# Two layer norms added to the residual stream in one VectorE instruction a tile, with their shifts kept for later

## The chip, the cores and the metric

One Trainium2 chip, all eight of its cores. Each core runs the same program on its own data, without exchange with the others. The time is the device time of one execution as the slowest core gives it, in microseconds (us). The engines of a core are TensorE (PE; its weight loads PEld), VectorE (DVE), ScalarE (ACT), GpSimd (POOL) and SyncE (SP), which here only issues transfers.

## The reference

Two layers, each an attention and a feed-forward block, on x of 2 batch rows x 1024 tokens x 128 features. Every block is wrapped in two layer norms (without gain and bias) and added to the stream:

```python
x = x + _layernorm(_L0_attn_ref(_layernorm(x)))   # 16 heads of 64, softmax
x = x + _layernorm(_L0_ffn_ref(_layernorm(x)))    # sigmoid encoder, router, top 2 of 8 experts, decoder, norm with gain and bias
x = x + _layernorm(_L1_attn_ref(_layernorm(x)))   # 8 heads of 16, linear (no softmax)
x = x + _layernorm(_L1_ffn_ref(_layernorm(x)))    # router, top 2 of 8 experts, GELU, 128 to 512 to 128
```

`_layernorm(x)` is `(x - mean) / sqrt(var + 1e-5)` over the 128 features of a token. It doesn't change if one number is added to all features of a token.

## The kernel before

A core takes one batch row whole (1024 tokens) through the first layer and up to the linear attention's sums over tokens, and its own 256 tokens (the first two tiles of its copy) from there on. Tokens lie on partitions in 8 tiles of 128 tokens x 128 features; `m.x` is the stream, `m.y` the attention's output. Behind attention the 8 tiles are worked in two halves of 4 tiles (512 tokens), `p` = 0 and 1.

Every engine has a program of its own, written out by hand in `behind_attention`; there is no scheduler. An engine goes through its instructions in the written order, and semaphores (`wait_ge`) hold it until another has done its part. `ch.link` makes VectorE wait for its own last instruction.

A norm takes four steps. VectorE gathers statistics (`stats`, lines 1009 and 1012: mean and variance to `mv`). ScalarE takes the square root (`root`, line 1020). VectorE inverts it (`inverse`, line 1027) and makes `shift = -mean * rstd` (`factors`, line 1032). Then both engines apply: VectorE subtracts and scales two tiles of a half (`apply`, line 1039), ScalarE the other two (`apply_scalar`, line 1048, which needs the shift).

Two norms are added to the stream of all 8 tiles. The one behind attention (the first place): `y_apply` puts the normed `m.y` into `post`, `add_y` (line 1730) adds `post` to `m.x`, 128x512 a half. The one behind the first feed-forward block (the second place): `again_apply` norms `post` into `decoded`, `add_ffn` (line 1812) adds that to `m.x`. Right behind each, `x_stats` and `x_apply` norm the new stream for the next block. ScalarE's part is followed in its program by casts of weights at the first place. After the second place comes the gram product (`add_gram`, line 1415) over all 8 tiles, then the linear attention; from then on only the core's own two tiles of `m.x` are used.

TensorE has warm-up matmuls between its products (`keep_warm`, line 81): 128x512 products whose result nobody reads, in groups of a fixed number with waits between them. At the first place they are groups of 9, 13, 5 and 4, then `turn_x(0)` (transposes, line 1295), 2 more, `turn_x(1)`. The 22 of the first two groups have a wait for ScalarE's first `post_scalar` between them, the 5 wait for the square root of the new stream's first half, the 4 for that of the second. At the second place there are 19, then 9, 8 and 5, and the 8 wait for `again_scalar`.

The last stage is a loop over 8 experts (lines 1889 to 1901): per expert VectorE multiplies the output by its gate (`part1`) and adds it up (`mixed1`); TensorE's next but one expert waits for `part1`. The last norm is added to the own tiles and stored.

Of the kernel before, what the change touches and what calls it, by code (L numbers as in the profile page):

```python
# [18 lines left out]
ALU = mybir.AluOpType  # L19
# [4 lines left out]
P = 128  # L24
# [7 lines left out]
OWN = 256  # L32
# [1114 lines left out]
def behind_attention(nc, m, s):  # L1147


    with ExitStack() as ctx:  # L1150
        def sb(name, shape, dt=F32):
            return ctx.enter_context(nc.sbuf_tensor(name, shape, dt))
# [52 lines left out]
        g1 = gating_buffers(sb, "g1", OWN_TILES)  # L1205
        gates1_T = sb("gates1_T", [EXPERTS, OWN])

# [7 lines left out]
        def list_of(a, tiles=TILES):  # L1215
            return [a[:, t, 0:P] for t in range(tiles)]
# [75 lines left out]
        def _(pe):  # L1292
# [207 lines left out]
            keep_warm(nc, m, C[0], 9)  # L1500
            pe.wait_ge(s["post_scalar"], 1)
            keep_warm(nc, m, C[0], 13)
# [45 lines left out]
            keep_warm(nc, m, C[0], 9)  # L1548
            pe.wait_ge(s["again_scalar"], 1)
            keep_warm(nc, m, C[0], 8)  # L1550
# [29 lines left out]
        def _(act):  # L1580
            norms = [Norms(nc, act, s, p, m.eps) for p in R2]

            def apply_half(p, src, out):
                return norms[p].apply_scalar(n[p], src, out, SCALAR_TILES)
# [51 lines left out]
            nc.scalar.copy(wo_T[:, :], D[1][:, 3 * P:4 * P]).then_inc(s["weights_T"], 1)  # L1636
            for p in R2:
                apply_half(p, list_of(half(m.y, p)), list_of(post[p])).then_inc(s["post_scalar"], 1)
            nc.scalar.copy(enc_hi[:, :], w.enc_raw[:, :])
# [29 lines left out]

            def again(p):  # L1670
                apply_half(p, list_of(post[p]), list_of(decoded[p])).then_inc(s["again_scalar"], 1)

            norms[0].root(n[0], TILES)
            norms[1].root(n[1], TILES)
            norms[1].apply_scalar(n[1], list_of(decoded[1]), list_of(post[1]), range(TILES)).then_inc(s["scaled_scalar"], 1)
            for p in R2:
                norms[p].root(n[p], TILES)
            for p in R2:
                again(p)
            for p in R2:  # L1680
# [14 lines left out]
            for k in range(STEPS1):  # L1695
                e, c = k // HC, k % HC
                act.wait_ge(s["hidden1_sum"], k + 1)
                wait(act, s["eout1"], k - HC + 1)
                nc.scalar.activation(hidden1[c][:, :], HID1[c][:, 0:OWN], ACT.Gelu, bias=w.b1[:, e, c:c + 1]
                                     ).then_inc(s["hidden1"], 1)  # L1700
                if k == 6:
                    act.wait_ge(s["gap1"], 1)

                    nc.scalar.activation(g1.gap[:, :], g1.gap[:, :], ACT.Tanh, scale=0.5).then_inc(s["tanh1"], 1)
                if k == 9:
                    act.wait_ge(s["gates1_turned"], 1)
                    nc.scalar.copy(gates1_T[:, :], A[1][0:EXPERTS, 0:OWN]).then_inc(s["gates1_T"], 1)
            norms[0].root(n[0], OWN_TILES)

        @block.vector  # L1710
        def _(dve):
# [12 lines left out]

            def y_apply(p):
                ch.link(apply_half(p, list_of(half(m.y, p)), list_of(post[p])))

            def add_y(p):
                dve.wait_ge(s["post_scalar"], p + 1)
                ch.link(nc.vector.tensor_tensor(half(m.x, p), half(m.x, p), post[p][:, :, :], ALU.add))  # L1730

# [74 lines left out]

            def again_apply(p):
                ch.link(apply_half(p, list_of(post[p]), list_of(decoded[p])))

            def add_ffn(p):  # L1810
                dve.wait_ge(s["again_scalar"], p + 1)
                ch.link(nc.vector.tensor_tensor(half(m.x, p), half(m.x, p), decoded[p][:, :, :], ALU.add))

            for p in R2:
# [3 lines left out]
                                  w.wo[:, :].rearrange("p (h d) -> p d h", h=HEADS1)).then_inc(s["wo_ordered"], 1)  # L1818
            for stage in (y_apply, add_y, x_stats):
                for p in R2:  # L1820
                    stage(p)
# [30 lines left out]
            again_stats(1)  # L1852
            for stage in (again_apply, add_ffn, x_stats, x_apply):
                for p in R2:
                    stage(p)
# [36 lines left out]
            for e in range(EXPERTS):  # L1892
# [5 lines left out]
                if e == 0:  # L1898
                    dve.wait_ge(s["bias1"], 1)
                old = by_tile(B[1], OWN_TILES) if e == 0 else mixed1[:, :, :]  # L1900
                ch.link(nc.vector.tensor_tensor(mixed1[:, :, :], old, part1[:, :, :], ALU.add))
# [23 lines left out]
mx_free mx_full neg_max_ready normalised pair_loaded q_lead raw_ready scores_ready sum_cols_ready v_copied v_made  # L1925
w_hi_ready w_out_loaded w_split weighed wv_hi_ready wv_split y_added again_scalar expert_out gate_rows gates_hi gates_lo hidden_sum outs scaled_scalar select gated attended
bias1 condensed cont_hi cont_lo dec_bias decode_sum decoded encoded eout1 ffn_dve gap gap1 gates gates1 gates1_T
gates1_turned gates_turned gk gk_made gram gram_sum hidden1 hidden1_sum logits logits1 mix mix_made mixed ones_behind
part1 post_scalar q_sum qT routed router rows rows_made spikes spikes2 split spread stored tanh1 two_rows vk vk_made
w1_hi w1_split w2_loaded w_hi weights weights_T weights_turned wo_ordered x1T x1T_hi x1T_lo x1_turned x2_turned xT2  # L1930
# [55 lines left out]
```

## Time and profile before

| | us |
|---|---|
| median of 3 runs | 500.62 |
| lowest, highest | 500.46, 502.05 |
| profiled execution, its own time | 500.56 |
| its span, slowest core (core 0) | 498.8 |
| spans of the eight cores | 493.4 to 498.8 |

Busy on core 0: TensorE 472.1 us (95%), VectorE 281.0 (56%), ScalarE 265.0 (53%), GpSimd 316.8 (64%), weight loads 247.9 (50%). Most of the span is the first attention, up to about 376 us; the stages behind it take the last 120 us. TensorE's busy share contains the warm-up matmuls, so it doesn't tell whether TensorE has work. "Granted clock" is the share of 2.4 GHz that TensorE gets: the records show 1.0 or 0.5, and means over a stretch lie between.

In a timeline row stand the start, the duration, the engine, the line of the kernel, the operation and its tiles, and in brackets how long the engine was idle before it and what ended that. A row of several instructions (x4) gives the time from the first one's start to the last one's end.

### The profile page before, as it was taken

To read this page: it belongs to the slowest core of one execution; us is meant where nothing else is said; L and a number is where in the kernel's file an instruction comes from. 1 tells how busy PE (TensorE), PEld (TensorE's weight loads), DVE (VectorE), ACT (ScalarE), POOL (GpSimd) and SP (SyncE) were. 2 spreads that over 40 slices of the span, in tenths; PEclk is the share of its full clock that TensorE was granted. 3 is DMA by queue.
4 is the path that set the end of the run, shared out by engine and by line. 5 is a ranking of instruction groups with operands and counts; after the bars stand their busy time and mean duration, and the time that the engine had idled before them with its cause. 6 is when DMAs were issued, how large, how long until landed. Compare 5 with 4: busy or idle time off the path is not lost. (4 is left out here: it accounts for less than half of the span.)

```text
span 498.8 us, 7368 instructions; the slowest of 8 cores (493.4 to 498.8 us)
## 1 busy us (share of the span) xinstructions
PE 472.1 (95%) x2733; PEld 247.9 (50%) x2733; DVE 281.0 (56%) x520; ACT 265.0 (53%) x407; POOL 316.8 (64%) x183
## 2 busy tenths in 40 slices
PE   6799999999999999999999999999999999968995
PEld 2454454545454544445545444444553454525795
DVE  6565565655557565655645656655347445592533
ACT  3866556554654655555555555545335764442554
POOL 3548786878778988888897979798743735000000
PEclk9999999999999999999999999999898989998999
DMA  3200010201100010132101001000005700000000
GB/s 98 50 13 1 2 30 5 59 1 33 28 17 23 12 30 2 32 66 17 33 17 19 23 2 34 2 21 23 1 0 147 193 0 1 1 0 1 1 3 11
DMA packets 31576, 13.07 MB, mean 26 GB/s; under 512 B 17450, under 2 KB 28468, under 8 KB 31540
## 3 DMA queue, kind: packets, MB, share of 16 engines
q1 hardware_dynamic: 31540, 12.60, 10.9%
q8 instruction: 22, 0.36, 0.3%
q14 instruction: 14, 0.11, 0.1%
HBM read 12.34 MB, written 0.19 MB: 25 GB/s over the span
## 5 line engine op out<-in xcount | busy, mean ns | idle before, releaser
L993 POOL TENSOR_TENSOR key_sum<-key_sum,probs 128x1024 f32<-128x1024 f32 (+1 forms) x96 | 223.6, 2329 | 46.0 <-ACT probs L634 37.3
L778 DVE TENSOR_REDUCE maxima<-mx 128x2 f32<-128x1024 f32 x120 | 146.9, 1224 | 118.3 <-PE mx L337 118.2
L634 ACT ACTIVATE probs<-scores 128x1024 f32<-128x1024 f32 x128 | 124.4, 1023 | 77.7 <-PE scores L382 65.5
L403 PE MATMUL pv<-probs,v 128*64 128x512 f32 x512 | 125.3, 611 | 0.0
L337 PE MATMUL mx<-ka,q_hi 64*128 64x512 f32 x248 | 63.3, 506 | 1.7 <-ACT ka L590 1.2
L403 PEld LDWEIGHTS pv<-probs,v 128*64 128x64 f32 x512 | 31.4, 137 | 55.5 <-issue 50.6
L382 PE MATMUL scores<-q_hi,kd_hi 64*128 64x512 f32 x256 | 54.3, 419 | 0.0
L382 PE MATMUL scores<-q_hi,kd_lo 64*128 64x512 f32 x256 | 50.8, 391 | 0.0
L382 PE MATMUL scores<-q_lo,kd_hi 64*128 64x512 f32 x256 | 50.5, 389 | 0.0
L337 PEld LDWEIGHTS mx<-ka,q_hi 64*128 64x128 f32 x248 | 23.4, 184 | 44.6 <-issue 22.7
L993 POOL TENSOR_TENSOR key_sum<-probs 128x1024 f32<-128x1024 f32 (+1 forms) x16 | 36.8, 2301 | 9.9 <-ACT probs L634 9.8
L81 PE MATMUL C_half<-ident_bf 128*128 128x512 bf16 x106 | 25.7, 380 | 5.8 <-ACT rstd_half L1020 4.4
L640 ACT COPY raw<-pv 128x512 f32<-128x512 f32 x16 | 9.4, 586 | 34.3 <-PE pv L403 34.3
L382 PEld LDWEIGHTS scores<-q_hi,kd_lo 64*128 64x128 f32 x256 | 24.3, 184 | 5.6
L382 PEld LDWEIGHTS scores<-q_lo,kd_hi 64*128 64x128 f32 x256 | 24.2, 185 | 5.2
L382 PEld LDWEIGHTS scores<-q_hi,kd_hi 64*128 64x128 f32 x256 | 24.4, 186 | 4.4 <-issue 2.2
L977 POOL TENSOR_TENSOR heads_out<-raw,inv_sum 128x512 f32<-128x512 f32 x14 | 17.9, 1278 | 8.1 <-DMA inv_sum<-inv_sums 8.1
L654 ACT CAST shift<-misc 128x512 bf16<-128x512 f32 x16 | 9.4, 586 | 21.7 <-PE misc L356 21.7
L81 PEld LDWEIGHTS C_half<-ident_bf 128*128 128x128 bf16 x106 | 9.9, 98 | 18.4 <-ACT rstd_half L1020 7.4
L316 PE MATMUL misc<-xT_hi,w_hi 128*128 128x512 f32 x32 | 16.0, 501 | 1.0 <-DVE w_lo L732 0.6
L438 PE MATMUL misc<-w_out,heads_out 128*128 128x128 f32 x112 | 16.2, 288 | 0.0
L438 PEld LDWEIGHTS misc<-w_out,heads_out 128*128 128x128 f32 x112 | 13.6, 191 | 4.7 <-issue 4.7
(338 smaller groups left out, 649.4 us busy)
## 6 DMA issues: line engine op xcount, KB each, us to landing
inv_sum<-inv_sums SPq DMA_DIRECT2D x28, 128.0 KB, 3.1
w_raw<-in_L_ffn_W_dram SPq DMA_DIRECT2D x8, 256.0 KB, 5.3
w<-in_L_ffn_W_dram SPq DMA_DIRECT2D x8, 256.0 KB, 7.2
w_raw<-in_L_attn_W_qkv_dram SPq DMA_DIRECT2D x8, 128.0 KB, 2.2
sum_cols<-row_sum SPq DMA_DIRECT2D x56, 1.0 KB, 1.7
x<-in_L_attn_data_dram SPq DMA_DIRECT2D x4, 128.0 KB, 3.5
probs<-in_L_attn_W_qkv_dram SPq DMA_DIRECT2D x2, 256.0 KB, 5.1
w_out<-in_L_attn_W_out_dram SPq DMA_DIRECT2D x1, 512.0 KB
```

The lines of the kernel that those rows point to most:

```text
L81: nc.tensor.matmul(bank[:, 0:BANK], m.ident_bf[:, :], m.ident_bf[:, :].unsqueeze(1).broadcast_to([P, TILES, P]), start=True, stop=True)
L316: nc.tensor.matmul(out[:, :], w_hi[:, j, :], xT_hi[:, cols], start=True, stop=False)
L337: last = nc.tensor.matmul(out[:, h, :], q_hi[st % 2][HALF[h], tok], ka[st % 2][HALF[h], C[kc]], start=True, stop=True)
L382: last = nc.tensor.matmul(out[:, h, :], keys[b][HALF[h], tok], queries[b][HALF[h], C[c]], start=restart and part == 0, stop=not restart an ...
L403: last = nc.tensor.matmul(pv[HALF[h], :], v[:, kt, cols], probs[:, u % RING, h, :], start=kt == 0, stop=kt == KEY_TILES - 1)
L438: last = nc.tensor.matmul(out[:, tok], heads_out[:, tok], w_out[:, half // 2, :], start=True, stop=True)
L634: nc.scalar.activation(probs[:, u % RING, :, :], scores[u % 2][:, :, :], ACT.Exp, scale=HD ** -0.5).then_inc(s["exp_done"], 1)
L640: nc.scalar.copy(raw[:, :], pv[:, :]).then_inc(s["raw_ready"], 1)
L654: nc.scalar.copy(shift[:, :], got(name)[:, :]).then_inc(s["misc_free"], 1)
L778: nc.vector.tensor_reduce(maxima[:, i // 2, :, i % 2], mx[:, :, :], X, ALU.max).then_inc(s["mx_free"], 1)
L977: nc.gpsimd.tensor_tensor(heads_out[:, :], raw[:, :], inv_sum[:, :], ALU.mult).then_inc(s["normalised"], 1)
L993: nc.gpsimd.tensor_tensor(key_sum[half % 2][:, heads, :], old, probs[:, u % RING, heads, :], ALU.add).then_inc(s["keys_added"], 1)
```

## The change

The normed output is no longer formed. With `rstd` known, one VectorE instruction a tile does `x = src * rstd + x`, on all four tiles of a half. What is missing is the shift, `-mean * rstd`, one number per token. The next norm doesn't see it. For the own two tiles it is kept at both places (`own_shift`) and added to the stream inside the last expert loop, at expert 4, ahead of that expert's addition. ScalarE has no part left in these two norms. TensorE's two waits on it become waits for VectorE's first half. `gates1_T` takes the place of a tile that is free by then.

```diff
-        gates1_T = sb("gates1_T", [EXPERTS, OWN])
+        gates1_T = mixed[1][0:EXPERTS, 0:OWN]
+        own_shift = sb("own_shift", [P, 2, OWN_TILES])
...
             keep_warm(nc, m, C[0], 9)
-            pe.wait_ge(s["post_scalar"], 1)
+            pe.wait_ge(s["residual"], 1)
             keep_warm(nc, m, C[0], 13)
...
             keep_warm(nc, m, C[0], 9)
-            pe.wait_ge(s["again_scalar"], 1)
+            pe.wait_ge(s["residual"], 3)
             keep_warm(nc, m, C[0], 8)
...
-            for p in R2:
-                apply_half(p, list_of(half(m.y, p)), list_of(post[p])).then_inc(s["post_scalar"], 1)
...
-            for p in R2:
-                again(p)
...
-            def y_apply(p):
-                ch.link(apply_half(p, list_of(half(m.y, p)), list_of(post[p])))
+            def residual(p, src, which):
+
+                norms[p].inverse(n[p], TILES)
+                for t in range(TILES):
+                    x = m.x[:, p * TILES + t, :]
+                    last = nc.vector.scalar_tensor_tensor(out=x, in0=src[t], scalar=n[p].rstd[:, t:t + 1], in1=x,
+                                                          op0=ALU.mult, op1=ALU.add)
+                if p == 0:
+                    last = nc.vector.scalar_tensor_tensor(
+                        out=own_shift[:, which, :], in0=n[0].mv[:, 0:OWN_TILES, 0], scalar=-1.0,
+                        in1=n[0].rstd[:, 0:OWN_TILES], op0=ALU.mult, op1=ALU.mult)
+                last.then_inc(s["residual"], 1)
+                dve.wait_ge(s["residual"], 2 * which + p + 1)
 
             def add_y(p):
-                dve.wait_ge(s["post_scalar"], p + 1)
-                ch.link(nc.vector.tensor_tensor(half(m.x, p), half(m.x, p), post[p][:, :, :], ALU.add))
+                residual(p, list_of(half(m.y, p)), 0)
...
-            def again_apply(p):
-                ch.link(apply_half(p, list_of(post[p]), list_of(decoded[p])))
-
             def add_ffn(p):
-                dve.wait_ge(s["again_scalar"], p + 1)
-                ch.link(nc.vector.tensor_tensor(half(m.x, p), half(m.x, p), decoded[p][:, :, :], ALU.add))
+                residual(p, list_of(post[p]), 1)
...
-            for stage in (y_apply, add_y, x_stats):
+            for stage in (add_y, x_stats):
...
-            for stage in (again_apply, add_ffn, x_stats, x_apply):
+            for stage in (add_ffn, x_stats, x_apply):
...
+                if e == EXPERTS // 2:
+                    for t in range(OWN_TILES):
+                        nc.vector.tensor_scalar(own[:, t, :], own[:, t, :], own_shift[:, 0, t:t + 1],
+                                                own_shift[:, 1, t:t + 1], ALU.add, ALU.add)
```

VectorE at the first place, from the weight copy to the statistics of the new stream (`post_half` is `post`, `rstd_half` is `rstd`; a line's number is that of its own kernel):

```order
 L1817 COPY wo_ordered<-wo 128x128
 L1027 RECIPROCAL rstd_half<-rstd_half 128x4
-L1032 SCALAR_TENSOR_TENSOR shift<-mv,rstd_half 128x4
-L1039 TENSOR_SCALAR post_half<-y,mv,rstd_half 128x128 x2
-L1027 RECIPROCAL rstd_half<-rstd_half 128x4
-L1032 SCALAR_TENSOR_TENSOR shift<-mv,rstd_half 128x4
-L1039 TENSOR_SCALAR post_half<-y,mv,rstd_half 128x128 x2
-L1730 TENSOR_TENSOR x<-x,post_half 128x512 x2
+L1724 SCALAR_TENSOR_TENSOR x<-y,rstd_half,x 128x128 x4
+L1727 SCALAR_TENSOR_TENSOR own_shift<-mv,rstd_half 128x2
+L1027 RECIPROCAL rstd_half<-rstd_half 128x4
+L1724 SCALAR_TENSOR_TENSOR x<-y,rstd_half,x 128x128 x4
 L1009 BN_STATS stats_half<-x 128x6 x4
```

The shift, the two scalings and the addition of each half give way to four instructions of 128x128; the second place reads the same, with `post_half` for `y`.

ScalarE at the first place, from its activations on the attention's output to the casts of weights:

```order
-L1048 ACTIVATE post_half<-y,shift,rstd_half 128x128 x4
-L1639 CAST enc_hi<-enc_raw 128x256
-L1640 CAST r_hi<-r_raw 128x64
-L1641 CAST dec_bias<-dec_b 64x128
-L1642 CAST e_hi<-e_raw 128x1024
+L1636 COPY qkv_T<-D_half 128x384
+L1637 COPY wo_T<-D_half 128x128
+L1638 CAST enc_hi<-enc_raw 128x256
+L1639 CAST r_hi<-r_raw 128x64
+L1640 CAST dec_bias<-dec_b 64x128
+L1641 CAST e_hi<-e_raw 128x1024
```

The four activations into `post_half` are gone, and the casts of the feed-forward weights follow the two copies (`qkv_T`, `wo_T`, which stay where they were) at once.

VectorE in the last expert loop, at expert 4:

```order
-L1901 TENSOR_TENSOR decoded_half<-decoded_half,post_half 128x256
+L1905 TENSOR_TENSOR decoded_half<-decoded_half,post_half 128x256
 L1895 TENSOR_TENSOR post_half<-A_half,g_gates 128x256
-L1901 TENSOR_TENSOR decoded_half<-decoded_half,post_half 128x256
+L1902 TENSOR_SCALAR x<-x,own_shift 128x128 x2
+L1905 TENSOR_TENSOR decoded_half<-decoded_half,post_half 128x256
```

The two scalar additions on the own tiles stand between that expert's product and its sum.

## Rows read from the trace of the kernel before

**Rows 1.** spans of the cores (span, mean granted clock)
```profile
core 0: 498.8 us, clock 0.985
core 1: 495.1 us, clock 0.991
...
core 5: 495.0 us, clock 0.987
```

**Rows 2.** timeline, core 0, first place: start us, duration us, engine, line, operation
```profile
380.95 0.17 DVE L1027 RECIPROCAL rstd_half<-rstd_half 128x4 f32<-128x4 f32 x1
381.23 0.96 POOL L1266 MEMSET e_lo<- 128x1024 f32 x1
381.24 1.10 DVE L1039 TENSOR_SCALAR post_half<-y,mv,rstd_half 128x128 f32<-128x128 f32 x2
...
382.66 0.60 DVE L1039 TENSOR_SCALAR post_half<-y,mv,rstd_half 128x128 f32<-128x128 f32 x2
383.29 1.42 DVE L1730 TENSOR_TENSOR x<-x,post_half 128x512 f32<-128x512 f32 x2
384.74 0.87 DVE L1009 BATCH_NORM_STATS2 stats_half<-x 128x6 f32<-128x128 f32 x4
```

**Rows 3.** timeline, core 0, second place
```profile
442.36 0.14 DVE L1027 RECIPROCAL rstd_half<-rstd_half 128x4 f32<-128x4 f32 x1
...
443.67 1.90 PE L81 MATMUL C_half<-ident_bf 128*128 128x512 bf16 x8 [1.34 <-ACT decoded_half L1048]
...
445.62 0.87 DVE L1009 BATCH_NORM_STATS2 stats_half<-x 128x6 f32<-128x128 f32 x4
```

**Rows 4.** timeline, core 0, first place, TensorE
```profile
381.25 4.91 PE L81 MATMUL C_half<-ident_bf 128*128 128x512 bf16 x22
...
386.42 2.21 PE L81 MATMUL C_half<-ident_bf 128*128 128x512 bf16 x9 [0.25 <-ACT rstd_half L1020]
...
388.52 0.63 PE L1295 MATMUL A_half<-ident,xn_half 128*128 128x128 f32 x4
```

**Rows 5.** timeline, core 0, finish_first on VectorE
```profile
437.37 1.13 DVE L1793 SCALAR_TENSOR_TENSOR post_half<-post_half,rstd_half,ln_b 128x128 f32<-128x128 f32 x4
```

**Rows 6.** timeline, core 0, gate matmuls and gram product
```profile
399.79 1.95 PE L1339 MATMUL A_half<-r,router_half 64*128 64x8 f32 x16
...
449.40 3.66 PE L1415 MATMUL B_half<-xn_half 128*128 128x129 f32 x16 [0.85 <-ACT xn_half L1048]
```

**Rows 7.** timeline, core 0, expert loop on VectorE
```profile
487.44 0.42 DVE L1895 TENSOR_TENSOR post_half<-B_half,g_gates 128x256 f32<-128x256 f32 x1 [2.32 <-PE B_half L1493]
```

**Rows 8.** stretches, core 0: busy us and count by engine, granted clock, DMA share, GB/s
```profile
374.35:377.75 3.40, 3.40 (x10) 1.21 (x8) 1.53 (x5) 2.34 (x6) 0.00 (x0) 0.50 0.01 2
...
401.70:405.00 3.30, 3.30 (x9) 2.62 (x9) 2.81 (x13) 1.74 (x3) 0.00 (x0) 0.50 0.00 0
449.45:452.80 3.35, 3.35 (x16) 3.35 (x17) 0.21 (x1) 0.60 (x2) 0.00 (x0) 0.50 0.02 5
```

**Rows 9.** stretches at the end of attention, cores 1, 3 and 5 in this order
```profile
373.15:376.50 3.35, 3.35 (x15) 1.33 (x12) 1.82 (x5) 2.63 (x6) 0.00 (x0) 0.50 0.01 2
...
370.90:374.30 3.40, 3.40 (x21) 2.08 (x20) 1.61 (x6) 1.65 (x5) 0.00 (x0) 0.50 0.01 2
...
372.80:376.15 3.35, 3.35 (x18) 1.66 (x15) 1.82 (x5) 2.17 (x5) 0.00 (x0) 0.50 0.01 2
```

**Rows 10.** timeline, core 1, gate matmuls and gram product
```profile
399.23 1.95 PE L1339 MATMUL A_half<-r,router_half 64*128 64x8 f32 x16
...
447.31 2.02 PE L1415 MATMUL B_half<-xn_half 128*128 128x129 f32 x16 [0.85 <-ACT xn_half L1048]
```

**Rows 11.** timeline, gram of core 3, then gate matmuls and gram of core 5
```profile
445.61 2.02 PE L1415 MATMUL B_half<-xn_half 128*128 128x129 f32 x16 [0.85 <-ACT xn_half L1048]
...
399.14 1.95 PE L1339 MATMUL A_half<-r,router_half 64*128 64x8 f32 x16
...
447.25 2.02 PE L1415 MATMUL B_half<-xn_half 128*128 128x129 f32 x16 [0.85 <-ACT xn_half L1048]
```

More of the change, by code:

```diff
@@ L1668, in _ @@
             decode(1)
-            def again(p):
-                apply_half(p, list_of(post[p]), list_of(decoded[p])).then_inc(s["again_scalar"], 1)
             norms[0].root(n[0], TILES)
@@ L1706, in _ @@
                     act.wait_ge(s["gates1_turned"], 1)
-                    nc.scalar.copy(gates1_T[:, :], A[1][0:EXPERTS, 0:OWN]).then_inc(s["gates1_T"], 1)
+                    nc.scalar.copy(gates1_T, A[1][0:EXPERTS, 0:OWN]).then_inc(s["gates1_T"], 1)
             norms[0].root(n[0], OWN_TILES)
@@ L1925 @@
 mx_free mx_full neg_max_ready normalised pair_loaded q_lead raw_ready scores_ready sum_cols_ready v_copied v_made
-w_hi_ready w_out_loaded w_split weighed wv_hi_ready wv_split y_added again_scalar expert_out gate_rows gates_hi gates_lo hidden_sum outs scaled_scalar select gated attended
+w_hi_ready w_out_loaded w_split weighed wv_hi_ready wv_split y_added expert_out gate_rows gates_hi gates_lo hidden_sum outs scaled_scalar select gated attended
 bias1 condensed cont_hi cont_lo dec_bias decode_sum decoded encoded eout1 ffn_dve gap gap1 gates gates1 gates1_T
 gates1_turned gates_turned gk gk_made gram gram_sum hidden1 hidden1_sum logits logits1 mix mix_made mixed ones_behind
-part1 post_scalar q_sum qT routed router rows rows_made spikes spikes2 split spread stored tanh1 two_rows vk vk_made
+part1 residual q_sum qT routed router rows rows_made spikes spikes2 split spread stored tanh1 two_rows vk vk_made
 w1_hi w1_split w2_loaded w_hi weights weights_T weights_turned wo_ordered x1T x1T_hi x1T_lo x1_turned x2_turned xT2
```

## The prediction, made before the changed kernel was run

> **What bounds the kernel now.** I read the spans of the cores first. The time is that of the slowest core: core 0 takes 498.8 us, core 1, with the same program, 495.1 us, core 5 495.0 us [rows 1]. The profiled execution took 500.56 us, so 1.76 us lie around core 0's span; the median of the runs shown is 500.62 us, within 0.1 us of it. So two things can move the time: the path through one core, and what makes core 0 slower than core 1.
>
> Then the chain of waits around the two places that the diff touches. In both, VectorE goes from one instruction to the next without a pause (norm statistics, reciprocal, scaling, addition, statistics), and the next product waits for its result. First place: from 380.95 (first reciprocal) to 384.74 (statistics of the new stream) [rows 2], 3.79 us. Second place: from 442.36 to 445.62 [rows 3], 3.26 us. Elsewhere the diff touches only the expert loop at the end.
>
> TensorE, however, has an order of its own at the first place. It issues 22 warm-up matmuls in one go from 381.25, then 9 more from 386.42, then turns the normalised stream at 388.52 [rows 4]. 22 of them last 4.91 us [rows 4], 8 last 1.90 us [rows 3], so one more costs (4.91 - 1.90) / 14 = 0.215 us: these matmuls are time, not just filling.
>
> **The change, part by part.** *First place, VectorE.* Per half it loses the shift, two scalings and one 128x512 addition, and gets four two-tensor instructions of 128x128; the first half also gets a small one for the kept shifts. Four of the same kind with the same operands in SBUF, one per tile, take 1.13 us in finish_first [rows 5]. After: 0.20 (the reciprocal's 0.17 [rows 2] and 0.03 for its semaphore) + 1.13 + 0.12 for the kept shift and its semaphore (an estimate, from the 0.14 to 0.17 of the small reciprocals) + 0.20 + 1.13 + 0.04 for the last semaphore = 2.82 us, against 3.79: 0.97 less. Of this 0.5 is the first pair of scalings, which took 1.10 us beside a GpSimd memset of 0.96 us while the second pair took 0.60 [rows 2].
>
> Does the memset hold the new instructions as well? No row shows a two-tensor instruction beside a memset. If the first waits to the memset's end (381.23 + 0.96 = 382.19), the place takes 2.82 + 1.04 = 3.86 us, 0.07 more than now; if not, 2.82. I take 2.82, since the nearest row, the slowed scaling, is another kind of instruction. On this the Trainium skill, page SBUF — State Buffer, section "Who interferes with whom", says that a VectorE instruction with two SBUF inputs collides with a GpSimd one that reads SBUF, not with one that only writes, and that one in a two-port mode collides with either; the slowed scaling beside the memset agrees, the new form is shown by no run so far. By that page the sum stays at 2.82; by a lock against any GpSimd work it would be 3.86.
>
> *First place, what arrives.* The group of 9 waits for a square root of the first half, which comes 0.97 earlier. But the 22 matmuls start by another wait, which doesn't move, and end at 381.25 + 22 x 0.215 = 385.98. So the 9 start there, not at 386.42 - 0.97. They take 9 x 0.215 = 1.94 and the turn follows 0.06 later: 387.98 instead of 388.52. The turn's inputs, which come with VectorE's work, are there before that. I take 0.5 us off the path; 0.6 at most, -0.07 at worst. TensorE's new wait, for the first residual (380.95 + 0.20 + 1.13 + 0.12 = 382.4), falls inside the 9 matmuls ahead of it and costs nothing. ScalarE loses four activations here, so its four casts of weights start and end earlier by these; GpSimd's subtractions follow them and then wait for the normalised stream as now. Neither is late.
>
> *Second place.* No GpSimd work here. After: 0.18 (the reciprocal's 0.14 [rows 3] and 0.04) + 1.13 + 0.12 + 0.20 + 1.13 + 0.04 = 2.80, against 3.26: 0.46 less. TensorE's warm-up group of 8 [rows 3] starts when the first half is done, 0.1 later than now, and ends well before the next group may start (443.8 + 1.9 = 445.7, against statistics that begin at 445.16 and take over a microsecond a half); the gram product at 449.40 [rows 6] waits for the normalised stream, so all 0.46 arrive. Bounds: 0.3 if each new instruction is 0.02 longer, 0.5 if the kept shift hides.
>
> *The end.* Two scalar additions on the core's own tiles, 0.60 us by the pair in rows 2, stand before expert 4's sum. VectorE waits 2.32 us for TensorE before each expert's product there [rows 7]; TensorE needs the product's release, not the sum's. Nothing; uncovered it would be 0.6. The gate rows' new home costs nothing.
>
> The path gets 0.50 + 0.46 = 0.96 us shorter. By that alone: 498.8 - 0.96 + 1.76 = 499.6 us.
>
> **The clock.** Core 0 has stretches at half the granted clock (1.2 instead of 2.4 GHz): at the end of attention, at 401.70 and at 449.45 [rows 8]. The last begins with the gram product: 3.66 us there, 2.02 on core 1, where it runs at 2.4 GHz [rows 6, 10]. From the gram to the end core 0 needs 498.8 - 449.40 = 49.4, core 1 495.1 - 447.31 = 47.8: 1.6 us for this stretch. From the small gate matmuls to the gram it is 49.61 against 48.08: 1.5 us for the one at 401.70. Cores 0, 2, 4, 6 and 7 have the stretch at the gram, cores 0 and 4 the one at 401.70, cores 1, 3 and 5 neither. Ahead of the gram TensorE has done only 13 warm-up matmuls in 5.7 us. The Trainium skill, page TensorE: Matmul & The Clock Gate, part 1, says that too little recent activity halves the clock; the sparse work before both stretches agrees.
>
> What sorts the cores is where the work stands behind the end of attention's half-clock stretch. The gram begins 449.40 - 377.75 = 71.65 us behind it on core 0 and meets the fall; 71.31 (445.61 - 374.30) on core 3, 70.81 on core 1 and 71.10 on core 5, without it [rows 6, 8 to 11]. The gate matmuls begin 22.04 behind it on core 0, with the fall; 22.73 on core 1 and 22.99 on core 5, without [rows 6, 8 to 11]. The change leaves attention alone, so it subtracts 0.96 from the first distance and 0.50 from the second. Core 0's gram comes to 70.7, among those without: -1.6, span 498.8 - 0.96 - 1.6 = 496.2. But the gate matmuls of cores 1 and 5 come to 22.2 and 22.5, near core 0's 22.04: +1.5 each, and that pushes their gram back to 71.4 and 71.67, core 5 on core 0's old place: 495.0 - 0.96 + 1.5 + 1.6 = 497.1. This is my forecast: 497.1 + 1.76 = 498.9 us.
>
> **Rivals.**
> (a) As forecast, but no core gets both falls. For: core 5's 22.5 lies between with and without. Core 0 decides: 496.2 + 1.76 = 498.0.
> (b) The falls stay where they are, on cores that set the end, or others like core 0 inherit them. For: five cores met it. Against: the distances sort all cores I looked at. 499.6.
> (c) The first place gives nothing, since the memset holds the new instructions: only 0.46 arrive, 500.1.
> (d) Slower: a late core keeps both falls. Core 0 has both now; if its distances stay in reach, or the new start of the 9 warm-ups, without a pause before them, leaves the later stretch thinner, a third fall may come, for example at the linear attention behind the gram. Price 1.5 [rows 6, 10]: 499.6 + 1.5 = 501.1. With (c) on top 501.6, with two such stretches 502.6. It decides as soon as one core among the slowest has one stretch more than now. Against: the second place gets denser, not sparser.
> (e) The change does not do what it says: excluded as far as the order of instructions shows it, at both places the additions are gone.
>
> **How the numbers follow.** Forecast 0.35, (a) 0.20, (b) 0.27, (c) 0.09, (d) 0.09. What a measurement of this kernel can tell from no change is about 0.3%, 1.5 us, so faster means below 499.1. (a) lies there, the forecast with two thirds of its chance, of (b) little: 0.46 faster. Of (d) something over a half, where (c) or a second stretch joins it, is counted as slower, above 502.1 or near it: 0.05. The rest, 0.49, is the same. The range 497.6 to 500.8 leaves out (d) and the edges of the others.
>
> **What would show it.** Right: at the first place eight 128x128 instructions of about 0.28 us apart and the statistics about 2.8 us behind the first reciprocal; the 31 warm-up matmuls without a gap and the turn about 0.5 earlier; statistics 0.46 earlier at the second place; the gram at 2.0 us on core 0; a half-clock stretch near the gate matmuls on cores 1 and 5. Wrong: the first of the new instructions near 1 us long (memset); all cores' half-clock stretches where they were; a wait of VectorE for ScalarE's square root at either place; TensorE waiting in the expert loop around expert 4.

## The result

Over 20 runs each the kernel before has a median of 501.82 us and the changed one 499.40 us (497.68 to 501.41). The ratio is 0.9953, with a 95% interval of 0.9939 to 0.9966: 0.47% faster, about 2.35 us on the 500.6 us that the prediction started from. The forecast was 498.9 us from that base, 1.7 us less; the ratio puts the measured time at 500.62 x 0.9953 = 498.3 us, and the profiled execution took 498.34 us. The time lies in the range, between the forecast and rival (a), and below the 499.1 us that the prediction set for "faster", to which it gave a chance of 0.46. Two of the 20 runs before are slow ones (539.68 and 560.02 us, where the others end at 503.91), and the ratio leaves them out. In e10 below the same kernel ran again: ratio 0.9967, 1.65 us by the same base.

Spans of the changed kernel's cores (span, mean granted clock):

```profile
core 0: 496.6 us, clock 0.980
core 1: 495.0 us, clock 0.987
...
core 4: 496.6 us, clock 0.987
core 5: 495.8 us, clock 0.987
```

Core 4 is the slowest with 496.6 us (rounded, core 0 has the same); core 0 of [rows 1] had 498.8.

**The first place after**, timeline of core 4; the columns are those of [rows 2]:

```profile
381.35 0.17 DVE L1027 RECIPROCAL rstd_half<-rstd_half 128x4 f32<-128x4 f32 x1
381.56 1.14 DVE L1724 SCALAR_TENSOR_TENSOR x<-y,rstd_half,x 128x128 f32<-128x128 f32 x4
...
381.63 0.96 POOL L1267 MEMSET e_lo<- 128x1024 f32 x1
381.66 6.85 PE L81 MATMUL C_half<-ident_bf 128*128 128x512 bf16 x31
...
382.61 0.15 DVE L1727 SCALAR_TENSOR_TENSOR own_shift<-mv,rstd_half 128x2 f32<-128x2 f32 x1
382.80 0.18 DVE L1027 RECIPROCAL rstd_half<-rstd_half 128x4 f32<-128x4 f32 x1
...
383.01 1.14 DVE L1724 SCALAR_TENSOR_TENSOR x<-y,rstd_half,x 128x128 f32<-128x128 f32 x4
...
384.19 0.87 DVE L1009 BATCH_NORM_STATS2 stats_half<-x 128x6 f32<-128x128 f32 x4
...
388.35 0.60 PE L1296 MATMUL A_half<-ident,xn_half 128*128 128x128 f32 x4
```

Four two-tensor instructions take 1.14 us, also beside the memset of 0.96 us, which had stretched the scalings of [rows 2] to 1.10. From the first reciprocal (381.35) to the statistics of the new stream (384.19) pass 2.84 us instead of 3.79. TensorE's 31 warm-up matmuls have become one block, and the turn starts 388.35 - 381.66 = 6.69 us behind its start, where [rows 4] had 388.52 - 381.25 = 7.27. Only 0.57 us of VectorE's 0.95 arrive.

**The second place after**:

```profile
442.24 0.14 DVE L1027 RECIPROCAL rstd_half<-rstd_half 128x4 f32<-128x4 f32 x1
...
442.42 1.14 DVE L1724 SCALAR_TENSOR_TENSOR x<-post_half,rstd_half,x 128x128 f32<-128x128 f32 x4
443.48 0.15 DVE L1727 SCALAR_TENSOR_TENSOR own_shift<-mv,rstd_half 128x2 f32<-128x2 f32 x1
443.66 0.18 DVE L1027 RECIPROCAL rstd_half<-rstd_half 128x4 f32<-128x4 f32 x1
443.69 1.90 PE L81 MATMUL C_half<-ident_bf 128*128 128x512 bf16 x8 [1.48 <-DVE own_shift L1727]
443.88 1.14 DVE L1724 SCALAR_TENSOR_TENSOR x<-post_half,rstd_half,x 128x128 f32<-128x128 f32 x4
445.05 0.87 DVE L1009 BATCH_NORM_STATS2 stats_half<-x 128x6 f32<-128x128 f32 x4
...
448.83 2.02 PE L1416 MATMUL B_half<-xn_half 128*128 128x129 f32 x16 [0.85 <-ACT xn_half L1048]
```

2.81 us from the reciprocal to the statistics, against 3.26 in [rows 3]. The gram product takes 2.02 us; in [rows 6] it took 3.66.

**The clock after**, stretches of core 4, columns as in [rows 8]:

```profile
374.55:377.95 3.40, 3.40 (x10) 1.21 (x9) 1.73 (x5) 2.55 (x6) 0.00 (x0) 0.50 0.01 2
401.85:405.20 3.35, 3.35 (x10) 2.57 (x9) 2.60 (x12) 2.27 (x4) 0.00 (x0) 0.50 0.00 0
448.85:452.20 3.35, 2.89 (x21) 2.32 (x22) 0.53 (x2) 1.00 (x3) 0.00 (x0) 1.00 0.02 5
```

The end of attention and the stretch at 401.85 behind the gate matmuls run at half the clock (1.2 GHz), the gram and what follows at 2.4 GHz. The stretch at the gram is gone on all eight cores, where five had it; the one behind the gate matmuls is on four (3, 4, 5 and 7), where two had it.

Measured from VectorE's first statistics of the attention's output, the pieces of a core are the same to a few hundredths on all cores of a kernel. That takes the end of attention, which differs by some microseconds from core to core and from execution to execution, out of the comparison (two cores of the changed kernel, 6 and 7, take 47.88 and 47.93 us from the gram to the end, the others 47.72 to 47.74):

| us | before | after |
|---|---|---|
| statistics to first turn (first place) | 10.09 | 9.52 |
| first turn to gate matmuls | 11.26 | 11.23 |
| gate matmuls to gram, full clock | 48.08 | 47.65 |
| the same with a half-clock stretch | 49.6 | 49.2 |
| gram to end, full clock | 47.74 | 47.73 |
| the same with a half-clock stretch | 49.4 | none seen |

The path is 0.57 + 0.43 + 0.03 + 0.01 = 1.04 us shorter, of which the 0.04 of the last two is within the spread of these pieces. No other piece has moved, so I put the rest of the 2.35 down to the clock: a core that had both stretches (core 0 before, 120.4 us from the statistics to the end) is now one with the first alone (core 4, 117.7). That compares one execution with one. Over all executions of e10's comparison it holds for the slowest core and not for the average one: the slowest core's span is 1.75 us shorter (499.65 to 497.90), the mean of all eight only 1.15 (496.96 to 495.81, 95% interval 0.77 to 1.53), about the path. My reading is that the clock's share is a gain where one core had both stretches, and that on the average core what goes at the gram comes back at the gates.

### The profile page after: what moved, and what is told of

It reads as the page before. It is cut to its first block and busy times, and to the rows that moved or that the text cites. A ratio compares the mean times of both kernels' runs of the same rounds, so it can differ in the third digit from the quotient of the medians.

```text
span 496.6 us, 7360 instructions; the slowest of 8 cores (493.7 to 496.6 us)
## 1 busy us (share of the span) xinstructions
PE 472.7 (95%) x2733; PEld 248.4 (50%) x2733; DVE 278.7 (56%) x524; ACT 262.0 (53%) x399; POOL 316.5 (64%) x183
```

## The experiments

Each kernel ran on one chip beside the kernel before. In the profiled execution of each I read the pieces above and the half-clock stretches of all eight cores. The last column is the mean span of the eight cores over all executions that enter the ratio, as microseconds below that of the kernel before on the same chip, with the half width of its 95% interval:

| kernel | first place | gate matmuls to gram, full clock | cores with the stretch at the gates | at the gram | ratio to before, 95% | mean core, us less |
|---|---|---|---|---|---|---|
| before | 10.09 | 48.08 | 2 | 5 | | |
| after | 9.52 | 47.65 | 4 | 0 | 0.9953 (0.9939, 0.9966) | not recorded |
| e1 first place only | 9.52 | 48.11 | 5 | 2 | 0.9983 (0.9969, 0.9996) | 0.75 (0.36) |
| e2 second place only | 10.09 | 47.64 | 2 | 1 | 0.9989 (0.9974, 1.0005) | 1.00 (0.52) |
| e3 before, more warm-ups at the gram | 10.09 | 48.10 | 3 | 0 | 0.9982 (0.9966, 0.9999) | 0.99 (0.40) |
| e4 before, memset moved | 9.82 | 48.11 | 4 | 4 | 1.0009 (0.9996, 1.0022) | 0.13 (0.30) |
| e5 after, two warm-ups fewer | 9.14 | 47.68 | 6 | 1 | 0.9957 (0.9935, 0.9979) | 1.38 (0.48) |
| e6 e5 and two in the pause | 9.13 | none | 8 | 0 | 0.9932 (0.9907, 0.9957) | 2.61 (0.54) |
| e7 after, none at the gram | 9.52 | 47.65 | 5 | 5 | 0.9979 (0.9959, 0.9998) | 0.39 (0.38) |
| e8 after, GpSimd reads | 11.34 | 47.62 | 2 | 0 | one execution | |
| e9 e6 and gates in two pieces | 9.13 | 48.13 | 1 | 0 | 0.9939 (0.9917, 0.9961) | 2.25 (0.42) |
| e10 after again | 9.52 | 47.63 | 6 | 1 | 0.9967 (0.9947, 0.9987) | 1.15 (0.38) |
| e11 after, shifts added late | 9.52 | 47.65 | 3 | 0 | one execution | |
| e12 e9 without the pause's two | 9.14 | 48.12 | 2 | 0 | 0.9944 (0.9925, 0.9964) | 2.13 (0.64) |

The durations repeat to a few hundredths of a microsecond and carry a verdict by themselves. The counts are of one execution each, and change from one to the next (after and e10 are one kernel). The ratios are those of the slowest of eight cores, which is why their intervals are wide.

**What sorts the stretches.** The forecast measured how far behind the end of attention's last half-clock stretch the work stands. Over all traces, with the ends taken from the clock records, this distance sorts the cores; only at two of the bounds themselves, 21.46 and 71.39 us, do cores with one distance differ. The table is of the ten kernels whose work around the gates is that of before (all but e6, e8, e9 and e12), 77 cores:

| gate matmuls begin, us behind attention's stretch | cores | stretch at the gates |
|---|---|---|
| 21.35 and 21.46 | 2 | none there, one at about 424 us instead |
| 21.46 to 22.33 | 33 | one, 1.55 us |
| 22.42 to 22.52 | 7 | one of double length, 3.1 us |
| 22.55 to 23.57 | 35 | none |

Three more cores (core 0 after, core 1 of e10, core 6 of e11) had their last stretch of attention some 15 us earlier, 37 us ahead of the gates, and none behind it until the end. The gram product with the fillers of before ahead of it (8 and 5) meets half the clock at 71.39 to 71.86 (14 cores) and not at 69.98 to 71.39 or at 73.2 to 73.7 (47 cores). The kernel before and the changed one share these bounds. So for given work the place decides; that the work decides too is what e3, e7 and e9 show.

**e1 and e2: each place alone.** In e1 the second place is the old one:

```diff
             def add_ffn(p):
-                residual(p, list_of(post[p]), 1)
+                dve.wait_ge(s["again_scalar"], p + 1)
+                ch.link(nc.vector.tensor_tensor(half(m.x, p), half(m.x, p), decoded[p][:, :, :], ALU.add))
```

(with `again_apply`, ScalarE's `again` and TensorE's wait back), in e2 the first.

> Only the first place is changed (residual in one instruction a tile behind attention, its shift added at expert 4); the second place is as before. Theory: the path loses 0.57 us (statistics of y to the first turn 9.52 instead of 10.09), and the gram product, that much earlier behind attention's half-clock stretch (about 71.0 instead of 71.6 us), no longer meets half the clock: no core has a half-clock stretch at the gram, ratio 0.995 to 0.998, about 2 us in the cores that had it. Rival, the gain is the path alone and the clock's stretches stay: gram still 3.66 us on most cores, ratio about 0.999.

> Only the second place is changed (its shift added at expert 4); the first place is as before. Theory: reciprocal to statistics 2.81 instead of 3.26 us, path 0.45 shorter, statistics of y to the turn 10.09 as before; the gram begins 71.1 to 71.2 us behind attention's half-clock stretch, which is just among those without a fall: 2.02 us on all or nearly all cores, ratio 0.996 to 0.998. Rival, path alone: ratio 0.999 and the gram at 3.66 us.

The lengths came as expected: 9.52 with the old 48.11 in e1, 10.09 with 47.64 in e2. So the two gains add up and have nothing to do with each other. The clock did not follow so neatly, and both ratios (0.9983 and 0.9989) miss the ranges expected. Two cores still have the stretch at the gram in e1 and one in e2, not none; and two cores of e1 have a stretch at the gates of twice the length. Core 2 of e1, attention's last stretch, the double one, and the gate matmuls, which begin 22.44 us behind the end of the first:

```profile
374.20:377.60 3.40, 3.40 (x20) 1.80 (x17) 1.82 (x5) 2.04 (x5) 0.00 (x0) 0.50 0.01 2
401.45:408.20 6.75, 6.75 (x19) 4.88 (x20) 3.52 (x16) 4.09 (x9) 0.40 (x1) 0.50 0.00 0
```

```profile
400.04 2.29 PE L1340 MATMUL A_half<-r,router_half 64*128 64x8 f32 x16
```

It costs this core 51.18 - 48.11 = 3.07 us from the gates to the gram, twice the 1.55 of a single one. e1's ratio, 0.17% with an interval down to 0.04%, is the path and little more. Either place thins the stretches at the gram; only with both are they nearly gone.

**e3: the clock without the path.** The kernel before, with more warm-up matmuls in TensorE's idle time:

```diff
-            keep_warm(nc, m, C[0], 8)
+            keep_warm(nc, m, C[0], 14)
             pe.wait_ge(s["root"][0], 5)
-            keep_warm(nc, m, C[0], 5)
+            keep_warm(nc, m, C[0], 8)
```

> The kernel before with 14 instead of 8 and 8 instead of 5 warm-up matmuls at the second place, in TensorE's idle time there; nothing else. Theory (sparse work ahead of the gram lowers its clock): no half-clock stretch at the gram, 2.02 us there, path unchanged within 0.1 us, 1.6 us less on the cores that had it, ratio about 0.997. Rival (the fall hangs on time alone, or on something else than TensorE's own work): gram at 3.66 us on most cores, ratio 1.000.

TensorE around the gram, core 0 of e3:

```profile
441.91 3.19 PE L81 MATMUL C_half<-ident_bf 128*128 128x512 bf16 x14 [1.35 <-ACT decoded_half L1048]
...
445.54 1.90 PE L81 MATMUL C_half<-ident_bf 128*128 128x512 bf16 x8 [0.44 <-ACT rstd_half L1020]
...
447.64 2.02 PE L1415 MATMUL B_half<-xn_half 128*128 128x129 f32 x16 [0.20 <-ACT xn_half L1048]
```

The product takes 2.02 us on all eight cores, the pieces of the path are those of before, and the ratio is 0.9982. This is shown: the clock's fall at the gram hangs on what TensorE does ahead of it, and matmuls that nobody reads keep it up. Four of its cores have the gram at 71.58 to 71.75 us behind attention's stretch, where the fillers of before let the clock fall on every core. The gain in the slowest core, 0.18%, is smaller than the 0.3% expected, while the mean core gained 0.99 us. My reading is that the stretch at the gates still sets the slowest one (core 3 of this execution has one of double length, 51.19 to the gram, and the longest span, 499.5 us).

**e7: the opposite.** The changed kernel without the last group:

```diff
             pe.wait_ge(s["root"][0], 5)
-            keep_warm(nc, m, C[0], 5)
```

> The changed kernel without the 5 warm-up matmuls right ahead of the gram product; nothing else. Theory (what spares the gram is the work that TensorE has done when the clock is set, with the gram's earlier start as part of it): the half-clock stretch at the gram is back on some cores, 3.6 us there and 1.6 us more in them, ratio to before 0.997 to 1.000. Rival (only the place of the gram in time counts): gram 2.02 us on all cores, ratio 0.9953 as the changed kernel.

Core 6:

```profile
440.85 2.12 PE L81 MATMUL C_half<-ident_bf 128*128 128x512 bf16 x9 [1.56 <-ACT rstd_half L1020]
444.45 1.90 PE L81 MATMUL C_half<-ident_bf 128*128 128x512 bf16 x8 [1.48 <-DVE own_shift L1727]
449.58 2.90 PE L1416 MATMUL B_half<-xn_half 128*128 128x129 f32 x16 [3.23 <-ACT xn_half L1048]
```

The stretch is back on five cores, 2.56 to 3.52 us for the product (2.90 here), and the ratio falls to 0.9979. TensorE waited 3.23 us ahead of the product, with nothing to do. Four of the five stand at 70.35 to 70.82 us, where no core with the 5 warm-up matmuls has it. With e3 this brackets it: the work of the kernel is the same, only the filler differs. (On core 7 the stretch lasts 13.7 us, on the others 3.4.)

**e4: the memset.** The kernel before, with the memset of `e1_lo` moved behind GpSimd's two small subtractions:

```diff
-            nc.gpsimd.memset(e1_lo[:, :, :].bitcast(F32), 0.0)
...
+            nc.gpsimd.memset(e1_lo[:, :, :].bitcast(F32), 0.0).then_inc(s["split"], 1)
+            pool.wait_ge(s["split"], 4)
             pool.wait_ge(s["xn_vector"], 2)
```

(and TensorE's wait for `split` raised from 4 to 5)

> The kernel before with GpSimd's memset of e1_lo moved from beside VectorE's first scalings to behind its two small subtractions; nothing else. Theory (the memset held the first scaling): both pairs of scalings take 0.60 us instead of 1.10 and 0.60, the new stream's statistics come 0.5 earlier, the 31 warm-up matmuls run without a pause and the turn comes 0.3 to 0.5 earlier; the gram then meets half the clock on fewer cores, ratio 0.996 to 0.999. Rival (the slow scaling has another cause): 1.10 stays, ratio 1.000.

Core 0 of e4:

```profile
383.43 0.16 POOL L1266 MEMSET r_lo<- 128x64 f32 x1
383.43 0.59 DVE L1039 TENSOR_SCALAR post_half<-y,mv,rstd_half 128x128 f32<-128x128 f32 x2
...
384.35 0.60 DVE L1039 TENSOR_SCALAR post_half<-y,mv,rstd_half 128x128 f32<-128x128 f32 x2
...
385.18 1.46 DVE L1731 TENSOR_TENSOR x<-x,post_half 128x512 f32<-128x512 f32 x2 [0.22 <-ACT post_half L1048]
...
388.52 0.96 POOL L1272 MEMSET e_lo<- 128x1024 f32 x1
...
390.45 0.63 PE L1296 MATMUL A_half<-ident,xn_half 128*128 128x128 f32 x4
```

The first pair of scalings takes 0.59 us instead of the 1.10 of [rows 2]: the memset had held it. The addition now waits 0.22 us for ScalarE's tiles, which VectorE's delay had covered, and of the 0.5 us 0.27 reach the turn (9.82 instead of 10.09). So moving the memset alone brings 0.27 of the first place's 0.57 us. The ratio, 1.0009, shows no gain and misses the expected 0.996 to 0.999; the stretch at the gram is on four cores against five, and all four have the one at the gates too, so the slowest core's time cannot tell a quarter of a microsecond.

**e8: an instruction that reads.** The changed kernel, with a subtraction in the memset's place:

```diff
-            nc.gpsimd.memset(e1_lo[:, :, :].bitcast(F32), 0.0)
+            nc.gpsimd.tensor_tensor(e1_lo[:, :, :], w.e1_raw[:, :, :], w.e1_raw[:, :, :], ALU.subtract)
```

> The changed kernel with GpSimd's memset of e1_lo replaced by a subtraction of e1_raw from itself into e1_lo, an instruction that reads the core's memory and lasts longer. Theory by the memory's shared port: VectorE's two-input instructions beside it are held until it ends, so the first four take about 1 to 2 us more than 1.14 and the statistics of the new stream come that much later. Rival (two-input instructions and GpSimd don't meet): 1.14 us for four as beside the memset.

Core 4 of e8, one execution:

```profile
382.18 2.78 DVE L1724 SCALAR_TENSOR_TENSOR x<-y,rstd_half,x 128x128 f32<-128x128 f32 x4
...
382.28 2.01 POOL L1267 TENSOR_TENSOR e_lo<-e_raw 128x1024 fp32r<-128x1024 f32 x1
...
384.85 0.72 POOL L1273 TENSOR_TENSOR enc_lo<-enc_raw,enc_hi 128x256 fp32r<-128x256 f32 x1 [0.48 <-ACT e_hi L1641]
384.88 0.72 DVE L1727 SCALAR_TENSOR_TENSOR own_shift<-mv,rstd_half 128x2 f32<-128x2 f32 x1
...
387.01 0.87 DVE L1009 BATCH_NORM_STATS2 stats_half<-x 128x6 f32<-128x128 f32 x4
```

The first four instructions take 2.78 us instead of 1.14: the first begins ahead of GpSimd's 2.01 us and takes its usual 0.35, the second takes 1.98, to about the end of GpSimd's. The kept shift takes 0.72 instead of 0.15, beside GpSimd's next subtraction of 0.72. The turn comes at 11.34 instead of 9.52. Beside the memset the same four took 1.14. By the Trainium skill, page SBUF — State Buffer, section "Who interferes with whom", a VectorE instruction with two inputs in this memory collides with a GpSimd one that reads it and not with one that only writes, and one in a two-port mode with either; the first two cases agree here (2.78 and 1.14), and so does the 1.10 of [rows 2] if those scalings run in such a mode, which no run shows.

**e5: what sets the turn.** The changed kernel with 11 instead of 13 warm-up matmuls in the second group.

> The changed kernel with 11 instead of 13 warm-up matmuls in the second group at the first place; nothing else. Theory (the 31 warm-up matmuls in one go, not VectorE, set the turn there): statistics of y to the turn 9.1 instead of 9.52 us, two matmuls of 0.215; the path 0.3 to 0.4 shorter, ratio to before about 0.9945. Rival (VectorE or ScalarE sets it): turn at 9.5 as in the changed kernel, ratio as there, 0.9953.

Core 3 (29 matmuls instead of 31):

```profile
383.62 6.42 PE L81 MATMUL C_half<-ident_bf 128*128 128x512 bf16 x29
389.93 0.63 PE L1296 MATMUL A_half<-ident,xn_half 128*128 128x128 f32 x4
```

The turn comes at 9.14, 0.38 earlier, close to the 0.43 of two matmuls. So TensorE's own filling had eaten the rest of VectorE's 0.95 us. The ratio, 0.9957, is that of the changed kernel within its interval: six cores have the stretch at the gates in this execution.

**e6, e9 and e12: the stretch at the gates.** e6 adds two warm-up matmuls to e5 in TensorE's pause ahead of the second router product:

```diff
             for p in R2:
+                if p == 1:
+                    keep_warm(nc, m, B[0], 2)
                 route(p)
```

> As e5, and with 2 warm-up matmuls in TensorE's 0.49 us pause ahead of the second half's router product, shortly before the small gate matmuls. Theory (sparse work around the gate matmuls lowers the clock there): the half-clock stretch at the gate matmuls, on half the cores of the changed kernel for 1.55 us, goes or comes on fewer cores; path within 0.1 us of e5; ratio 0.991 to 0.994. Rival (they don't count or come in the wrong stretch): the stretch on 3 to 5 of 8 cores as before, ratio as e5's.

Core 3 of e6:

```profile
398.55 0.61 PE L81 MATMUL B_half<-ident_bf 128*128 128x512 bf16 x2
...
400.27 1.95 PE L1340 MATMUL A_half<-r,router_half 64*128 64x8 f32 x16
```

The two fill the pause, and all eight cores have the stretch, with their gate matmuls 21.17 to 22.09 us behind attention's, mostly where the other kernels have it too. So there they don't take it away. But one execution doesn't settle the theory: the ratio, 0.9932, is in the range that it gave, and with e5's path the mean core is 2.61 us below before against 1.38 in e5 (8 and 11 executions). In executions that were not traced the two seem to help, and where is open. The 16 gate matmuls of 8 columns stay 1.9 us in one piece. e9 splits them:

```diff
-            for p in R2:
-                gate(p)
-            for e in range(2, EXPERTS):
+            gate(0)
+            expert_hidden(0, 2)
+            gate(1)
+            for e in range(3, EXPERTS):
                 expert_hidden(0, e)
```

> As e6 (11 warm-up matmuls in the second group, 2 in the pause), and the third expert's first product moved from behind the small gate matmuls to between their two halves. Theory (the 1.9 us of 8-column gate matmuls in one piece, after a pause, lower the clock): no half-clock stretch at the gate matmuls on nearly any core, so gate matmuls to gram 47.6 to 47.9 us on nearly all cores instead of 49.2; the gates themselves come 0.4 later, of which 0.1 may reach the path; ratio to before 0.990 to 0.992. Rival (the stretch comes from something else): it stays on half the cores or more, ratio as e6's 0.993.

Core 1 of e9, the gate matmuls, then the end of attention's stretch and the time in which the stretch at the gates would fall:

```profile
399.94 1.05 PE L1340 MATMUL A_half<-r,router_half 64*128 64x8 f32 x8
400.93 0.50 PE L1349 MATMUL D_half<-cont_half,e_hi 128*128 128x512 f32 x1
401.26 0.40 PE L1350 MATMUL D_half<-cont_half,e_lo 128*128 128x512 f32 x1
401.59 1.05 PE L1340 MATMUL A_half<-r,router_half 64*128 64x8 f32 x8
```

```profile
375.00:378.40 3.40, 3.40 (x11) 1.20 (x9) 1.82 (x5) 2.63 (x6) 0.00 (x0) 0.50 0.01 2
402.30:405.70 3.40, 3.40 (x18) 2.39 (x19) 2.64 (x12) 1.93 (x4) 0.00 (x0) 1.00 0.00 0
```

One core of eight has the stretch. e12 is e9 without the two in the pause:

> As e9, but without the 2 warm-up matmuls in the pause: only the third expert's first product stands between the two halves of the gate matmuls (and 11 warm-up matmuls in the second group). Theory 1, the unbroken 1.9 us of gate matmuls is what lowers the clock: the stretch at the gate matmuls stays on 0 to 2 of 8 cores as in e9, ratio 0.992 to 0.995. Theory 2, both additions were needed: it is on 3 or more cores, ratio 0.995 or more. Path as e9: turn at 9.13, gate matmuls to gram 48.1 us where no stretch falls.

Two of eight: splitting the gate matmuls takes the stretch away without the pause's matmuls. The distances show it better than the counts. In e9 and e12 ten cores begin their gates 21.41 to 22.54 us behind attention's stretch and none of them has one, where the unsplit gates of the table have one on 40 of 41; the three that have one stand at 21.16 to 21.33. But the split costs 0.48 us from the gates to the gram (48.13 against 47.65), where I had expected 0.1: TensorE reaches the turn of the gates 7.17 us behind their start (core 0 of e9) against 6.73 (core 4 of e5). A stretch costs 1.55. e9 has a median of 498.61 us and a ratio of 0.9939 (0.9917 to 0.9961), e10, the changed kernel in the same comparison, 499.40 us and 0.9967 (0.9947 to 0.9987). e9's expected 0.990 to 0.992 is missed. The order is as the pieces say, 0.38 less at the first place and fewer stretches, and by the mean core e9 is 1.1 us below e10 on the same chip (2.25 against 1.15, 95% interval 0.7 to 1.5), though the ratios' intervals overlap. e6, on another chip, has the lowest ratio (0.9932) and the largest gain of the mean core (2.61); which of e6, e9 and e12 is best is not shown.

**e10: the changed kernel again.**

> The changed kernel once more, on the chip of e9, as a measure for it: ratio to before 0.9953 within 0.0015, no half-clock stretch at the gram on nearly any core, the one at the gate matmuls on some. By my forecast's step a core whose gate matmuls come about 22.1 to 22.5 us behind attention's half-clock stretch would have both stretches; if one is among the eight this run shows it.

Core 5, stretches and gram:

```profile
372.90:376.20 3.30, 3.30 (x16) 1.55 (x15) 1.82 (x5) 2.23 (x5) 0.00 (x0) 0.50 0.01 2
400.30:403.60 3.30, 3.30 (x10) 2.70 (x10) 2.41 (x11) 1.37 (x2) 0.00 (x0) 0.50 0.00 0
448.00:451.30 3.30, 3.30 (x17) 3.30 (x17) 0.07 (x1) 0.47 (x2) 0.00 (x0) 0.50 0.02 5
```

```profile
447.82 3.62 PE L1416 MATMUL B_half<-xn_half 128*128 128x129 f32 x16 [0.85 <-ACT xn_half L1048]
```

This core has both stretches, 119.3 us from the statistics to the end against 116.1 on core 1 without any. Its gate matmuls began at 398.63, 22.33 us behind the end of attention's half-clock stretch by the clock records, its gram 71.52 us behind it. That is the combination that the forecast put on core 5.

**e11: the kept shifts behind the loop.**

```diff
-                if e == EXPERTS // 2:
-                    for t in range(OWN_TILES):
...
+            for t in range(OWN_TILES):
+                nc.vector.tensor_scalar(own[:, t, :], own[:, t, :], own_shift[:, 0, t:t + 1],
+                                        own_shift[:, 1, t:t + 1], ALU.add, ALU.add)
             norms[0].stats(n[0], list_of(mixed1, OWN_TILES))
```

> The changed kernel with the two additions of the kept shifts behind the expert loop, ahead of the last statistics, instead of at expert 4. Theory: uncovered there, they lengthen gram to end by their 0.6 us (about 48.3 instead of 47.75); rival: by less than 0.3, because they overlap with the last sum. At expert 4 they cost nothing: gram to end 47.75 in the changed kernel is that of the kernel before.

48.23 to 48.27 us from the gram to the end against 47.73: uncovered they cost 0.5 us, at expert 4 nothing.

## The prediction, step by step

**VectorE at the first place**: 2.82 us forecast, 2.84 measured; right, and so was taking the memset for harmless to the new instructions (e8 shows the case in which it wouldn't have been).

**What arrives there**: 0.50 forecast, 0.57 measured. The step that the warm-up matmuls cap it held (e5). The working gave 387.98 against 388.52, 0.54, of which I took 0.5. One term in it was off: it let the turn follow the last warm-up by 0.06, where [rows 4] give 388.52 - 386.42 - 9 x 0.215 = 0.16; in the changed kernel it was 6.69 - 31 x 0.215 = 0.03. That the size came so close is partly luck.

**The second place**: 0.46 forecast, 0.45 measured; all of it reaches the gram.

**The end**: nothing forecast, nothing measured; 0.5 if uncovered (e11), forecast 0.6.

**The sum of the path**: 0.96 forecast, 1.02 by its two terms, 1.04 with the two pieces that should not move.

**The clock at the gram**: forecast that the stretch leaves the cores that set the end, 1.6 us. It left all eight in the first profile and is on one of 24 cores in the three executions of this code and of e11. Right. Rival (b), stretches that stay, is out. The distances that it argued from sort the cores of the kernel before and of the changed one by the same bound, 71.39 us, so the gram's earlier place is what spared them. e3 and e7 move the bound by the filler alone. The prediction also called the work before both stretches sparse. Ahead of the gram that is so; ahead of the gates it is not by the profile, which has TensorE of core 0 before busy for 4.51 us of these 5.00:

```profile
395.00:400.00 5.00, 4.51 (x16) 1.75 (x13) 2.33 (x12) 2.53 (x4) 3.71 (x5) 1.00 0.05 14
```

**The clock at the gates**: forecast that it comes to more cores. With the first place as it was, 7 of 24 cores had it (before, e2, e3), with the first place changed 23 of 40 (after, e1, e7, e10, e11). That direction came out, in samples of one execution each. Of the two cores named, core 5 of the changed kernel has it and core 1 has not; their distances, 21.97 and 22.83, are not the 22.5 and 22.2 forecast, since attention ended elsewhere in this execution.

**The step that was mis-sized**: the 1.5 + 1.6 us for one core that gets both stretches and then sets the time. In the profile of the changed kernel no core had both; in e10 one of eight did. At the 22.5 us that the forecast gave core 5 the traces have neither single stretch nor gram's, but one of double length (seven cores at 22.42 to 22.52, 3.1 us), by chance the same price; both stretches came at 22.23 (e5) and 22.33 (e10). Core 5's span was forecast at 497.1; the slowest in the profile is 496.6, a core with the first stretch alone that came late out of attention. This is rival (a), put at 498.0 us, and most of the difference between 498.9 forecast and 498.3 measured. Which of the two a given execution shows depends on where the clock's stretches fall in it; the forecast took one profiled execution for all. So part of the nearness of the total is luck: the same kernel gives 2.35 us in one comparison and 1.65 in the other, against 1.7 forecast.

Rival (d), one stretch more on a late core, was not seen in this form; but single stretches of double length (e1, e2, e3, e5 and e7, one or two cores each), late stretches at 423 to 425 us on one core of e10, one of e7 and two of e8, and one of 13.7 us on a core of e7 were, and nothing in the prediction had them. Rival (c) is out by the 1.14 us beside the memset.

Left open: why the distances have these bounds, in particular why a narrow range gives a stretch of double length; what e6's two warm-up matmuls do in the executions that were not traced; and which of e6, e9 and e12 is best.

## What to carry to other kernels

An addition of a norm to a stream that the next step norms again needs only the scale: one instruction a tile, and the shift can wait for the few rows that are stored. When such an edit shortens the engine that seems to set the pace, count the fillers on the other engine: fixed groups of warm-up matmuls cap what arrives. And where the time is the slowest of several cores, read the granted clock of TensorE on every core, and take the mean over the cores beside the slowest: here the slowest core gained 1.65 to 2.35 us of a path that got 1.04 shorter, the average core 1.15. A half-clock stretch of 1.6 us went from the gram product, because it came earlier, and another came more often at the gates.

## What the runs showed of the hardware

A GpSimd memset holds a VectorE scaling with one tensor input (1.10 instead of 0.59 us for two) but not a two-tensor instruction (1.14 for four, as elsewhere); a GpSimd subtraction, which reads, holds the two-tensor one too (2.78). TensorE's clock fell to 1.2 GHz at the end of, or right behind, the 16 gate matmuls of 8 columns though the profile calls the engine busy for those 1.9 us, without a pause among them; with a full product between their two halves it fell on 1 and 2 cores of 8 (e9, e12) instead of 6 and 8 (e5, e6), and on none of ten at 21.41 to 22.54 us behind attention's stretch. Ahead of the gram, 22 warm-up matmuls instead of 13 kept the clock at 2.4 GHz (e3), and 8 instead of 13 let it fall at places where 13 had not (e7). The Trainium skill, page TensorE: Matmul & The Clock Gate, part 1, ties the clock to how busy the engine has recently been. By these runs the profile's busy time alone does not foretell the fall.
